# Score rounds of the second attention in pairs, and small loads moved to SyncE

## What was changed

The issues of the loads of `bs`, `ws` and of the weights of the first attention move from ScalarE to SyncE, and ScalarE raises `resid_ready` before it blanks its buffers. In the second attention rounds 0 and 1 follow each other, of scores and of transposed scores, and round 1 takes its tiles in the order of width 32 and then 64 (before, each round took first six tiles of width 64 and then twelve of width 32). ScalarE converts rounds 0 and 1 before the moves of q and k, and round 2 before the context's move. The gating's turn moves behind the projection of v and to the other bank, its matmuls behind the third score round; VectorE makes xq between v and the third maximum, and copies the gate's logits behind that maximum.

```diff
@@ -204,7 +204,7 @@
         TAIL = B - 4
         gate_banks = [bank_out] * (TAIL + 1) + [bank_s1, bank_pta, bank_s0]
         prefix_banks = [bank_out] * TAIL + [bank_s1, bank_pta, bank_ptb, bank_s0]
-        turn_banks = [bank_pre] * TAIL + [bank_out, bank_k0, bank_k1, bank_k0]
+        turn_banks = [bank_out] * (TAIL + 1) + [ bank_k0, bank_k1, bank_k0]
         gate_xT = [xT_wide] * (TAIL + 1) + [norm_wide, fnorm[1], xT_wide]
 
         def gate_cols(b):
@@ -513,6 +513,24 @@
             sp.dma_start(s_gelu[:, :], I["L0_ffn_s_gelu"].partition_broadcast(128)).then_inc(wf_loaded, 16)
             sp.dma_start(s_out[:, :], I["L0_ffn_s_out"].partition_broadcast(128)).then_inc(wf_loaded, 16)
 
+            sd = small_loaded
+            sp.dma_start(bs_col[:, :], I["L0_attn_bs"].partition_broadcast(128)).then_inc(sd, 16)
+            for h in range(8):
+                sp.dma_start(ws_col[HD * h:HD * h + HD, :], I["L0_attn_ws"].rearrange("(d o) -> d o", o=1)).then_inc(sd, 16)
+            w = w0_loaded
+            sp.wait_ge(w0_blank, 1)
+            for dst, wt, bias in ((wq0, "L0_attn_WqT", "L0_attn_bq"), (wk0, "L0_attn_WkT", "L0_attn_bk")):
+                for r, (lo, hi) in enumerate(((0, DA), (DA, D))):
+                    sp.dma_start(dst[0:hi - lo, r, 0:D], I[wt][lo:hi, :]).then_inc(w, 16)
+                    sp.dma_start(dst[0:hi - lo, r, D:WIDE], I[wt][lo:hi, DA:D]).then_inc(w, 16)
+                row = I[bias].rearrange("(o d) -> o d", o=1)
+                sp.dma_start(dst[DB:DB + 1, 1, 0:D], row).then_inc(w, 16)
+                sp.dma_start(dst[DB:DB + 1, 1, D:WIDE], row[:, DA:D]).then_inc(w, 16)
+            for dst, wt, bias in ((wv0, "L0_attn_WvT", "L0_attn_bv"), (wo0, "L0_attn_WoT", "L0_attn_bo")):
+                sp.dma_start(dst[:, 0, :], I[wt][0:DA, :]).then_inc(w, 16)
+                sp.dma_start(dst[0:DB, 1, :], I[wt][DA:D, :]).then_inc(w, 16)
+                sp.dma_start(dst[DB:DB + 1, 1, :], I[bias].rearrange("(o d) -> o d", o=1)).then_inc(w, 16)
+
             for n, name in enumerate("qkv"):
                 sp.dma_start(wsrc[n][0][:, :], I[f"L1_attn_W{name}"][0:DA, :]).then_inc(w1_loaded, 16)
                 for h in range(2):
@@ -911,13 +929,16 @@
 
         @block.scalar
         def _(act):
-            sd = small_loaded
             act.dma_start(tok_w[:, :], I["L0_tok_w"].rearrange("d o -> (d o)").partition_broadcast(128)).then_inc(tok_loaded, 16)
             act.dma_start(tok_b[:, :], I["L0_tok_b"].partition_broadcast(128)).then_inc(tok_loaded, 16)
             xv = I["x"].rearrange("b (t p) d -> p (b t) d", p=128)
             for n in (1, 3):
                 act.dma_start(x_all[:, 8 * n:8 * n + 8, :], xv[:, 8 * n:8 * n + 8, :]).then_inc(x_loaded[n], 16)
+
             act.preload_act_table_set("exp_and_others")
+            act.wait_ge(filled, 1)
+            act.wait_ge(resid_blank, 1)
+            act.sem_inc(resid_ready, 2)
             act.wait_ge(consts, 1)
 
             def blank(part):
@@ -932,29 +953,6 @@
             for part in v_extra:
                 for n in range(2):
                     ins = blank(part[:, n, :, :].rearrange("p h v -> p (h v)"))
-            for n in (1, 3):
-                act.wait_ge(x_loaded[n], 16)
-            act.dma_start(bs_col[:, :], I["L0_attn_bs"].partition_broadcast(128)).then_inc(sd, 16)
-            for h in range(8):
-                act.dma_start(ws_col[HD * h:HD * h + HD, :], I["L0_attn_ws"].rearrange("(d o) -> d o", o=1)).then_inc(sd, 16)
-            w = w0_loaded
-            act.wait_ge(w0_blank, 1)
-            for dst, wt, bias in ((wq0, "L0_attn_WqT", "L0_attn_bq"), (wk0, "L0_attn_WkT", "L0_attn_bk")):
-                for r, (lo, hi) in enumerate(((0, DA), (DA, D))):
-                    act.dma_start(dst[0:hi - lo, r, 0:D], I[wt][lo:hi, :]).then_inc(w, 16)
-                    act.dma_start(dst[0:hi - lo, r, D:WIDE], I[wt][lo:hi, DA:D]).then_inc(w, 16)
-                row = I[bias].rearrange("(o d) -> o d", o=1)
-                act.dma_start(dst[DB:DB + 1, 1, 0:D], row).then_inc(w, 16)
-                act.dma_start(dst[DB:DB + 1, 1, D:WIDE], row[:, DA:D]).then_inc(w, 16)
-            for dst, wt, bias in ((wv0, "L0_attn_WvT", "L0_attn_bv"), (wo0, "L0_attn_WoT", "L0_attn_bo")):
-                act.dma_start(dst[:, 0, :], I[wt][0:DA, :]).then_inc(w, 16)
-                act.dma_start(dst[0:DB, 1, :], I[wt][DA:D, :]).then_inc(w, 16)
-                act.dma_start(dst[DB:DB + 1, 1, :], I[bias].rearrange("(o d) -> o d", o=1)).then_inc(w, 16)
-
-
-            act.wait_ge(filled, 1)
-            act.wait_ge(resid_blank, 1)
-            act.sem_inc(resid_ready, 2)
 
             def pick_move(b):
 
@@ -1122,18 +1120,16 @@
                     xqT_out(b + 1)
                 if real(b):
                     scale_round(b, 0)
+                    scale_round(b, 1)
                 if real(b + 1):
                     qk_move(b + 1, 0)
+                    qk_move(b + 1, 1)
                 if real(b):
-                    scale_round(b, 1)
-                if real(b + 1):
-                    qk_move(b + 1, 1)
+                    scale_round(b, 2)
                 if real(b - 1):
                     ctx1T_move(b - 1)
                 if b == B - 1:
                     gxT_move(TAIL)
-                if real(b):
-                    scale_round(b, 2)
                 if real(b + 1):
                     qk_move(b + 1, 2)
                 if real(b + 3):
@@ -1826,9 +1822,11 @@
                 max_round(b, 1)
                 if b:
                     v_move(b)
+                if b and real(b + 1):
+                    xq_make(b + 1)
+                max_round(b, 2)
                 if real(b - 4) or real(b - 5):
                     gate_move(b - 4)
-                max_round(b, 2)
                 tail_peaks(b)
                 shift_q(b)
                 if real(b - 1):
@@ -1847,8 +1845,6 @@
                     power_round(b, 2)
                 if real(b - 1):
                     add_out1(b - 1)
-                if real(b + 2):
-                    xq_make(b + 2)
 
             norm_beside(B - 2, B - 4)
             ctx1_divide(B - 1)
@@ -2176,14 +2172,13 @@
 
             def v_mm(c):
                 need(pe, added1, c - 1)
-                need(pe, gxT_ready, min(c - 3, TAIL))
                 x = xqT[c % 2]
                 for t in range(2):
                     ins = split_product(qkv_bank(c, 3)[:, t * D:(t + 1) * D],
                                         [(x[:, HALF[m], t * TA:t * TA + TA], w1parts[2][m][:, :]) for m in range(5)])
                 ins.then_inc(qkv_psum, 1)
 
-            def round_mm(slots, first, second, b, r):
+            def round_mm(slots, first, second, b, r, wide):
 
                 one, two = first[b % 2], second[b % 2]
 
@@ -2191,14 +2186,12 @@
                     return pe.matmul(slots[at:at + width, bank, slot, :], one[32 * j:32 * j + 32, r, lo:lo + width],
                                      two[32 * j:32 * j + 32, r, 0:KEEP], start=True, stop=True)
 
-                for j, lo, bank, slot, at in ((1, 64, 1, 0, 64), (2, 0, 2, 0, 0), (1, 0, 1, 0, 0),
-                                              (0, 64, 0, 0, 64), (3, 64, 2, 1, 64), (0, 0, 0, 0, 0)):
-                    block(j, lo, 64, bank, slot, at)
-
-                for j, lo, bank, slot, at in ((0, TA, 0, 1, 0), (2, 64, 2, 0, 64), (1, TA, 0, 1, 64),
-                                              (2, TA, 1, 1, 0), (3, 0, 2, 1, 0), (3, TA, 1, 1, 64)):
-                    for n in (0, 32):
-                        ins = block(j, lo + n, 32, bank, slot, at + n)
+                steps = (((1, 64, 1, 0, 64), (2, 0, 2, 0, 0), (1, 0, 1, 0, 0), (0, 64, 0, 0, 64), (3, 64, 2, 1, 64), (0, 0, 0, 0, 0)),
+                         ((0, TA, 0, 1, 0), (2, 64, 2, 0, 64), (1, TA, 0, 1, 64), (2, TA, 1, 1, 0), (3, 0, 2, 1, 0), (3, TA, 1, 1, 64)))
+                for n, width in enumerate(wide):
+                    for j, lo, bank, slot, at in steps[n]:
+                        for k in range(0, 64, width):
+                            ins = block(j, lo + k, width, bank, slot, at + k)
                 return ins
 
             def score_round(b, r):
@@ -2213,14 +2206,16 @@
                 if r == 2:
                     pe.wait_ge(qk_out, ROUNDS * b + 3)
                     pe.wait_ge(maxed1, ROUNDS * b + 1)
-                round_mm(score_slots[r % 2], q1, k1, b, r).then_inc(scored1, 1)
+                round_mm(score_slots[r % 2], q1, k1, b, r, (32, 64) if r == 1 else (64, 32)).then_inc(scored1, 1)
 
             def prob_round(b, r):
                 if r == 0:
                     pe.wait_ge(shifted1, b + 1)
+                if r == 1:
+                    need(pe, xqT_ready, min(b + 2, B))
                 if r == 2:
                     pe.wait_ge(scaled1, ROUNDS * b + 1)
-                round_mm(score_slots[(r + 1) % 2], k1, q1, b, r).then_inc(scoredT, 1)
```

(18 more changed lines are left out.)

## What the kernel has to compute

```python
xq = fake_quant_sym8(x)                    # one scale for all of x, clipped to -128..127
Q = (xq @ Wq + bq) ...; K = (xq @ Wk + bk) ...; V = (xq @ Wv + bv) ...   # 12 heads of 16
logits = einsum('bhnd,bhmd->bhnm', Q, K)
z = logits * LOG2E;  z = z - max(z, axis=-1)
zi = floor(z);  p = exp2(zi) * (1 + z - zi)
attn = p / sum(p)
h = h + (attn @ V) @ Wo + bo
```

## Where the time went without the edit

| | |
|---|---|
| time, median of 3 executions | 1312.71 us (1312.66 to 1315.25) |
| profiled execution: time / span | 1311.38 us / 1309.3 us |
| busy: PE, DVE, ACT, POOL | 82%, 82%, 77%, 66% |
| span of the second attention, from its first projections | about 930 to 1165 us |
| one late pass of it (start of one first round of transposed scores to the next: 1004.77 to 1021.64) | 16.87 us |
| conversion of one round by ScalarE (L1077), x48, mean | 1066 ns |
| maximum of one round by VectorE (L1647), x48, mean | 1268 ns |
| ScalarE's small DMA issues in the prologue | 15.94 to 29.1 us |

### Its profile

The page is one execution under the profiler, slowest core; times in us unless marked ns, Lnnn a source line. Parts: engine busy times, 40 slices in busy tenths (PEclk is TensorE's granted clock), DMA queues, the critical chain, the costliest instruction groups (busy, mean ns, idle before and its releaser), DMA issues. The chain is left out here.

```text
span 1309.3 us, 44013 instructions
## 1 busy us (share of the span) xinstructions
PE 1075.0 (82%) x18818; PEld 816.7 (62%) x18821; DVE 1075.5 (82%) x2086; ACT 1003.9 (77%) x962; POOL 859.1 (66%) x931
## 2 busy tenths in 40 slices
PE   2867877877877888787788877899799999998796
PEld 1554655655655566565556655799466777676595
DVE  6989999899999999999999998577666777878342
ACT  3389999899999999999999999588345555543242
POOL 2079889798898888889888889775001233334354
PEclk9989999999999999999999999999899999999798
DMA  7999999700000000000000000110000200002451
GB/s 186 350 361 358 355 342 335 257 11 10 11 2 10 11 3 11 10 9 4 11 10 3 11 10 2 51 24 1 2 4 3 66 19 17 17 20 60 122 154 51
DMA packets 78546, 107.83 MB, mean 82 GB/s; under 512 B 6963, under 2 KB 76489, under 8 KB 78356
## 3 DMA queue, kind: packets, MB, share of 16 engines
q1 hardware_dynamic: 66138, 90.93, 21.3%
q0 software_dynamic: 5360, 8.02, 1.9%
q10 hardware_dynamic: 6860, 6.12, 1.7%
HBM read 18.32 MB, written 83.85 MB: 78 GB/s over the span
## 5 line engine op out<-in xcount | busy, mean ns | idle before, releaser
L1002 ACT ACTIVATE work<-work 128x2864 f32<-128x2864 f32 (+1 forms) x272 | 707.7, 2726 | 9.9 <-DVE work L446 9.0
L446 POOL TENSOR_TENSOR work<-shared 128x1253 f32<-128x1253 f32 (+1 forms) x272 | 612.9, 2267 | 92.2 <-PE psum L1991 80.1
L1991 PE MATMUL psum<-work,ws_place 128*32 128x179 f32 x8640 | 393.9, 320 | 152.9 <-ACT work L1002 142.0
L446 DVE TENSOR_TENSOR work<-psum,shared 128x1611 f32<-128x1611 f32 (+3 forms) x288 | 488.0, 1722 | 0.7 <-PE psum L1991 0.2
L1991 PEld LDWEIGHTS psum<-work,ws_place 128*32 128x32 f32 x8640 | 263.1, 110 | 251.8 <-ACT work L1002 193.2
L991 ACT ACTIVATE pt_region<-psum,bs_neg 128x384 f32<-128x384 f32 x144 | 103.4, 719 | 2.5 <-PE psum L2003 2.5
L2191 PE MATMUL psum<-shared 32*32 32x179 f32 (+1 forms) x3456 | 99.1, 326 | 1.2 <-DVE peaks L1647 0.7
L1375 DVE SCALAR_TENSOR_TENSOR p_sb<-psum,bs_col,s_top 128x358 f32<-128x358 f32 x144 | 82.1, 570 | 14.9
L877 POOL DMA_INDIRECT xs_dram<-w_store,slot_i x24 | 28.5, 1189 | 83.3 <-DVE slot_i L1747 76.6
L1372 DVE TENSOR_REDUCE s_top<-psum 128x2 f32<-128x358 f32 x144 | 71.6, 498 | 7.9 <-PE psum L1991 6.8
L2003 PE MATMUL psum<-ident,p_sb 128*128 128x128 f32 x416 | 77.2, 293 | 0.0
(11 more groups left out here) (419 smaller groups left out, 2001.7 us busy)
## 6 DMA issues: line engine op xcount, KB each, us to landing
xs_dram<-pad_row SPq DMA_DIRECT2D x23, 3088.0 KB, 28.2
pt_region<-xs_dram ACTq DMA_DIRECT2D x19, 193.0 KB, 2.7
pt_region<-xs_dram SPq DMA_DIRECT2D x19, 193.0 KB, 2.8
xs_dram<-pad_row SPq DMA_DIRECT2D x1, 2895.0 KB, 26.8
pt_region<-v_sb SPq DMA_DIRECT2D x22, 96.0 KB
work<-in_x SPq DMA_DIRECT2D x2, 768.0 KB, 9.9
work<-in_x ACTq DMA_DIRECT2D x2, 768.0 KB, 12.7
work<-in_L_ffn_W2T SPq DMA_DIRECT2D x1, 1536.0 KB
```

The lines of the kernel that those rows point to most:

```text
L446: ins = eng.tensor_tensor(dst[:, a * KEEP:e * KEEP].rearrange("p (u s) -> p u s", s=KEEP), k[:, h * KP:h * KP + KEEP].unsqueeze(1).to_broa ...
L1002: act.activation(a, a, ACT.Tanh).then_inc(tanh_done, 1)
L1991: ins = pe.matmul(bank_s[p % 2][32 * quad:32 * quad + 32, at:at + KEEP], ws_place[:, j, :], arg_slot(n)[:, u * KEEP:(u + 1) * KEEP], start ...
```

## Expected

It took VectorE to pace the prologue's picks, ScalarE's tanh to limit the first attention, and a ring through all engines to bound the second. Terms: -6.4 + 5.6 = -0.8 us, leaning slightly better: 1311 us, range 1305 to 1317.

## Measured

The kernel needs nearly the same time, 0.26% less.

| | before | changed |
|---|---|---|
| time, median | 1313.01 us (20 executions, 1310.55 to 1315.3) | 1308.97 us (20 executions, 1305.69 to 1315.9) |
| ratio to before | | 0.9974, 95% interval 0.9962 to 0.9985 |
| profiled execution, span | 1309.3 us | 1304.5 us |

The changed kernel is faster by 0.26% by the ratio; the two medians are 4.0 us apart. Each trace is of one execution: that of the kernel before took 1311.38 us and that of the changed kernel 1306.18 us, 1.6 and 2.8 us less than their medians.

What follows compares the result with a forecast made beforehand.

Steps and rivals of the forecast that it cites:

- The signs of both parts: Whole kernel: the prologue gains 6.4 us and the second attention loses 5.6 us, pulling in opposite directions.
- The prologue was forecast at 6.4 us: Prologue: with the issues on SyncE, ScalarE's increment comes well ahead of TensorE's first-pick wait; 6.4 us gained.
- the first attention would carry the gain through: First attention: limited by ScalarE's tanh, it should carry the prologue's 6.4 us through.
- The second attention was forecast at +5.6 us: Second attention: +0.45 us for each of 12 gated passes and about 0.1 for the first three.
- The longer way by ScalarE: Before the context copy: one more conversion, +1.0 us; 0.45 us remains, as the projection started 0.55 us after the copy.
- The 0.4 us that VectorE got back: Before the first maximum: making xq (0.33 and 0.21 us) no longer stands there, so VectorE gets 0.4 us back.
- The copies were to cost 0.2 to 0.3 us: After the last maximum: copies of logits and places follow it, on the path to the peaks, 0.2 to 0.3 us.
- the context matmuls that wait for them: End of a pass: the last context matmuls wait for the copies of logits and places too, 0.15 us more.
- the premise that TensorE is not what ends last: Second attention: the loop is a ring through all engines, and TensorE is not what ends last there.
- a pair of rounds spares TensorE the 0.28 us of issue at the end of a round: Second attention: pairing rounds spares TensorE a change of tile shape, 0.28 us of issue per pair.
- the further 0.2 us: Second attention: about 0.2 us more spared to TensorE per pair of rounds, beside the 0.28 us of issue.
- a lean to the better side: Whole kernel: slight lean to faster, as part of ScalarE's order may overlap; 1311 us, faster by over 0.2% given 0.4.

## Looking back

### Why the prediction was right, and where its steps missed

The prediction was 1311 us in a range of 1305 to 1317, a gain in the prologue nearly given back in the second attention. The kernel takes 1308.97 us against 1313.01, 0.26% less by the ratio. The main cause of the gain is the prologue: with it alone the kernel takes 1302.94 us against 1312.69, 9.8 us less, and with the new second attention alone 1319.96 against 1313.23, 6.7 us more. The two ratios multiply to 0.9979; measured for both parts together is 0.9974.

The signs of both parts were right. Their sizes were both too small, by 1.7 us of gain and 1.4 us of loss, and it was luck that these two misses nearly cancel in the sum. Step by step:

- **The prologue was forecast at 6.4 us; the picks of the rows end 8.1 us earlier.** The mechanism was right: ScalarE raised the semaphore for the first pick behind its own DMA issues, so that TensorE began it at 29.35 us, and raises it now before them, so that TensorE's first pick starts at 21.54 us. The forecast went by VectorE's longest wait, 6.73 us, and took 6.4 of it without a reason for the rest; all its waits for TensorE in that stretch were 8.3 us, and 0.5 are left. The row of TensorE itself, a wait of 7.94 us, was the nearer measure. That the first attention would carry the gain through was right: with the prologue alone the picks end 8.4 us earlier and the kernel ends 9.8 us earlier. The Trainium skill says on its page "DMA: Bandwidth & Descriptors", section "Issuing engines are not separate DMA queues", that starting DMAs on more engines saves only the sequencer's time, usually small against the transfer. Here that time was what counted: 27 issues held ScalarE from 15.94 to 29.1 us with the first pick behind them.
- **The second attention was forecast at +5.6 us; its 15 intervals between passes grew by 6.96 us.** The longer way by ScalarE, whose third conversion now stands ahead of the context's move, was forecast at 0.45 us for each pass with gating. It is 0.38 us in most of them (5.24 instead of 4.86 us from the first conversion to the projection), 0.51 in one, and 5.0 us over all passes. That it is on the path is shown: with the context's move alone put ahead of the third conversion, the intervals fell by 5.75 us. The 0.4 us that VectorE got back was there as well (1.58 to 1.18 us), 5.0 us over all passes, so that these two cancel.
- **The mis-sized term of the pass is what follows the last maximum.** The copies were to cost 0.2 to 0.3 us and took 0.10; the context matmuls that wait for them were to cost 0.15 us, and the turn of the peaks comes 0.51 us later behind the copy of the peaks (0.97 instead of 0.46), 5.8 us over all passes. The last group of context matmuls, with its gap of issue, stands whole behind the copies. With the gate's columns in another bank this wait is gone, but only 0.15 us of the 0.51 comes back, since TensorE is then at work without a wait for another engine up to that point, with the gate's matmuls, which also moved behind the third round, ahead of the context. So the premise that TensorE is not what ends last did not hold for this step.
- **That a pair of rounds spares TensorE the 0.28 us of issue at the end of a round was wrong.** A pair takes 1.99 us when its second round takes the tile shapes in the reversed order, as in the changed kernel, and 1.93 us in the old order, and a round by itself 0.96 to 0.98 before the change. For the further 0.2 us the traces show less: a pass had six gaps ahead of rounds, 0.92 us in all, and has four, 0.72 us in all, so 0.1 us for each pair. Neither stood in a term of the sum. With the tile order undone the kernel takes 1309.05 us and its intervals 257.26 us, no change. The Trainium skill says on its page "TensorEngine Tiling (Array Packing)", section "Key Properties", that changing the tiling mode drains TensorE. The trace agrees, with gaps of 0.26 to 0.28 us between the two tile shapes of a round, and shows beside it that leaving one out gave nothing here.
- **The sum was -0.8 us with a lean to the better side; it is about -4.** The two terms above alone, -8.1 and +7.0, would leave -1.1. Two things that stood in no term of the pass nearly cancel: VectorE's third conversion to powers no longer meets a fill by GpSimd in six passes, and the way from the projection to the add is 1.2 us shorter in all, while from the first maximum to the last it is 1.2 us longer. In the profiled executions the first attention is also 5.5 us shorter, from first to last tanh, though the change does not touch it. Summed waits of ScalarE for VectorE before the tanh, in the kernel before and in the changed one:

```profile
ACT work L1002 <- DVE work L446: 9.0, 5, 4.0
```

```profile
ACT work L1000 <- DVE work L446: 3.8, 1, 3.8
```

Four waits, 5.0 us in all, between 200 and 254 us, are missing in the changed kernel. They differ from trace to trace, though: after the first wait there are 2.1 us of them in the other trace with the old prologue, and 0 to 1.8 us in the six with the new one. The stretch takes 738.2 and 736.1 us with the old prologue and 732.7 to 735.3 us with the new one, so a part of the gain may lie there; the pair of traces shown spans the whole of that range. The long fill of the expert buffer, issued by SyncE, runs in that time and starts at 45.3 instead of 32.8 us in the new order; whether it causes the waits was not tried, and stays open.

### What to carry to other kernels

Find what stands in a sequencer ahead of the instruction that others wait for: a semaphore raised behind a row of 27 small DMA issues cost 8 us here, and needed no faster engine, only another place. In a software pipeline that closes into a ring, price a new order by the step that each engine ends last in; grouping equal work on one engine pushed another engine's needed result back by a conversion of 1.07 us. When work moves behind the last result that others need, price what then stands behind it whole: here one group of context matmuls with its gap, 0.51 us a pass where 0.15 was forecast. And take the engine's own wait, with all the small waits that follow, as the size of a stall, not the longest wait of the engine behind it.

### What the runs showed of the hardware that was not expected

- Removing a change of tile shape did not shorten TensorE's work: 48 weight loads of 32 x 32 in a row took 0.75 us and 24 took 0.21, with the same 0.28 us behind both.
- VectorE's conversion of a round to powers (128 x 1074, uint32 to uint32) takes 0.70 to 0.83 us, and 1.10 to 1.26 us where a fill by GpSimd runs during a part of it. In the eight traces it met such a fill 24 times, in passes 9 to 14 of four kernels, and was never that long without one. No run moved the fill alone.
- After a slack stretch TensorE's granted clock is at its lower level, 1.2 GHz, and how long it stays there differs between the traces. The stretches just before and at the start of the second attention, from the busy time by window of the kernel before and of the changed one (columns: stretch, its length, busy time and instructions of PE, PEld, DVE, ACT and POOL, granted clock, DMA share, GB/s):

```profile
919.00:927.00 8.00, 3.76 (x12) 1.56 (x14) 7.03 (x34) 0.00 (x0) 0.12 (x4) 0.67 0.00 0
927.00:931.00 4.00, 3.77 (x33) 2.25 (x31) 1.06 (x6) 2.72 (x7) 0.00 (x0) 1.00 0.00 0
```

```profile
904.00:912.00 8.00, 4.26 (x10) 1.41 (x11) 6.83 (x31) 0.00 (x0) 0.23 (x5) 0.50 0.00 0
912.00:916.00 4.00, 4.00 (x14) 1.70 (x13) 1.41 (x8) 1.62 (x3) 0.00 (x0) 0.53 0.00 0
```

With a granted clock of 0.53 the warm-up matmuls that are queued ahead of the first transposes ran until 915 us, and the first conversion came 17.63 us after the maximum of x instead of 15.76. The trace of the kernel before is the only one with the short time: the seven others have 17.5 to 17.7 us, also that with the new prologue and the old attention (17.58) and that with the old prologue and the new attention (17.71). So neither part of the change is needed for it. It may differ by execution; with one trace of the kernel before, that stays open.
